# An expert layer's tokens gathered by indirect DMA from a table in DRAM instead of by TensorE with 0/1 matrices

## Chip, cores and metric

One core of one Trainium2 chip runs the whole program, four transformer layers, in one launch. The metric is the device time of one execution in microseconds (us); of several runs the median is given. PE is TensorE, DVE is VectorE, ACT is ScalarE, POOL is GpSimd and SP is SyncE, which in this kernel only issues DMAs.

## What is computed

The reference is four layers of attention and feed-forward on x of 4 x 256 x 256, float32. The change touches one of the eight parts, the feed-forward of the second layer, which the code calls layer 3: a mixture of 128 experts of which 48 are kept, with top-8 routing and at most 96 tokens an expert. Cut to what matters:

```
x = hidden_states.reshape(-1, 256)                 # 1024 tokens
probs = softmax(where(old_to_new == -1, -inf, x @ gate_weight.T))
top_v, top_i = top_k(probs, 8);  top_v /= sum(top_v)
flat_e = old_to_new[top_i].reshape(-1);  tok = repeat(arange(T), 8)
pos = position of each (token, expert) pair among the tokens of that expert
xb[flat_e, min(pos, 96)] = x[tok]                  # 48 experts x 96 slots x 256
g, u = split(einsum('ech,eoh->eco', xb[:, :96], gate_up_proj))
out = einsum('eci,ehi->ech', silu(g) * u, down_proj)
y = out[flat_e, min(pos, 95)];  w = top_v * (pos < 96)
final[tok] += y * w
```

## The kernel before

Float32 values are carried as two fp16 numbers, a high part and what is left, so most products are three matmuls (`mm3`: high by high, high by low, low by high). The slots of the 48 experts are worked on in 12 groups (`QUADS`) of 4 experts (`QUAD`). The 4 x 96 = 384 slots of a group (`QS`) are three chunks (`CHUNKS`) of 128. The 1024 tokens lie as 8 tiles (`NT`) of 128 partitions, the 256 features as 2 halves (`KT`).

Every engine has an instruction stream of its own, written out by hand in the order in which it runs, and waits on semaphores (`s3_...`). For a group q the steps are these:

- DVE's `one_hot(q)` (L1906 to L1917) compares each token's slot number with the numbers 1 to 96: six instructions make `hot`, 128 tokens x 8 tiles x 384 slots of 0 and 1, three chunks. There are two buffers of it.
- SP's `turn_chunks(q)` (L551) turns each chunk by one DMA transpose into `hot_t`, slots on partitions, and `expert_load` (L541) brings the weights of four experts, two groups ahead.
- PE's `gather(q)` (L973) multiplies the tokens `x16` (high and low, 128 x 128 blocks) by `hot`: 32 matmuls of 384 columns in two halves of 16, one for each half of the features. ACT's `gather_high` copies a half out of PSUM as fp16, DVE's `gather_low` (L1875) subtracts to get the low part; together they are `xe`, the group's tokens with features on partitions. Between the halves stands `slot_weights(q)` (L963), 24 small matmuls that pick each slot's routing weight from `wsplit` with the same 0/1 matrices.
- PE's `gate_up(q)` (L994), 48 matmuls; ACT's silu, DVE's product with it (L1936), ACT's rounding and DVE's remainder (L1939) make the hidden values.
- PE's `down(q)` (L1012), 21 matmuls; ACT (L1528) and DVE (L1946) scale the results by the slot's weight into `y16`, high and low, three chunks.
- PE's `combine(q)` (L1034) adds the three chunks to the tokens with `hot_t`, 48 matmuls into four banks of PSUM that gather the sum of all groups; the last group's is `combine_last` (L1041).

PE's stream is: `gather(0)`, `turn_weights`; then for each q `gate_up(q)`, `gather(q+1)`, `down(q)`, `combine(q-1)`; at the end `combine_last`. For q = 0 `map_weights` follows `gate_up(0)`. DVE's stream is: `one_hot(0)`, the router's last part, `new_weights` (it splits the routing weights in high and low), `gather_low(0)`, `one_hot(1)`; then for each q the hidden values, `weights_low(q+1)` (low parts of the next expert weights, L1903), `gather_low(q+1)`, `y16(q)`, `one_hot(q+2)`. SP's stream for each q is `turn_chunks(q)`, then the loads for group q+2. POOL splits the first four experts' weights (`experts3`, L612) and has nothing more to do in this loop.

Of the kernel before, what the change touches and what calls it, by code (L numbers as in the profile page):

```python
# [15 lines left out]
F32 = mybir.dt.float32  # L16
F16 = mybir.dt.float16
I16 = mybir.dt.int16
I32 = mybir.dt.int32
ALU = mybir.AluOpType  # L20
# [4 lines left out]
P = 128  # L25
# [94 lines left out]
def build(nc, w_blocks, w_experts, w_router, w_attn, x_in, ctxt, tok_ids, mask, g_all, l2_bias_rows, l2_bias_v,  # L120
          l4_gate, o2n_col, o2n_row, k_sel, k_rope, k_ident, k_ident16, k_tri, k_iota, k_slot, k_pick, out):
    ctx = ExitStack()
    with ctx:
# [3 lines left out]
        def sem(name):  # L127
# [46 lines left out]
        wsplit = sb("wsplit", [P, NT, P], F16)  # L174
# [94 lines left out]
        slot_no = sb("slot_no", [P, CAP])  # L269
        pick3 = sb("pick3", [P, CHUNKS, 2])  # L270
        w_slot = sb("w_slot", [P, 2, CHUNKS])
# [3 lines left out]
        x16 = [sel[:, a * NT * D:(a + 1) * NT * D].rearrange("p (t d) -> p t d", t=NT) for a in range(2)]  # L275
        hot = [ag[:, 3 * b * T:3 * (b + 1) * T].rearrange("p (c t s) -> p c t s", c=CHUNKS, t=NT) for b in range(2)]
        hot_t = [ag[:, (6 + 3 * b) * T:(9 + 3 * b) * T].rearrange("p (c t) -> p c t", c=CHUNKS) for b in range(2)]
        xe = [ag[:, 12 * T + 4 * b * QS:12 * T + 4 * (b + 1) * QS].rearrange("p (a k s) -> p a k s", a=2, k=KT)
              for b in range(2)]
# [113 lines left out]
        s3_g = sem("s3_g")  # L393
        s3_gh = sem("s3_gh")
        s3_gl = sem("s3_gl")
# [10 lines left out]
        s3_half = sem("s3_half")  # L406
# [57 lines left out]
        def _(sp):  # L464
# [86 lines left out]
            def turn_chunks(q):  # L551
                for c in range(CHUNKS):
                    sp.wait_ge(s3_hot, q * CHUNKS + c + 1)
                    if q > 1:
                        sp.wait_ge(s3_c, q - 1)
                    sp.dma_start(hot_t[q % 2][:, c, :].rearrange("p (k t) -> p k t", k=NT),
                                 hot[q % 2][:, c, :, :].rearrange("p t s -> p (t s)"),
                                 transpose=True).then_inc(s3_hot_t[q % 2], 16)

# [21 lines left out]
        def _(pool):  # L581
# [30 lines left out]
            def experts3():  # L612

                for e in range(QUAD):
# [8 lines left out]
                    nc.gpsimd.tensor_tensor(lo, w, hi, ALU.subtract).then_inc(we_first, 1)  # L623

# [37 lines left out]
            def attention4():  # L662
# [89 lines left out]
                pool.wait_ge(s3_c, QUADS)  # L752
# [52 lines left out]
        def _(pe):  # L805
# [32 lines left out]
            def transpose_weights(l):  # L838
                f = SELECTED.index(l)
                pe.wait_ge(s_ws, f + 1)  # L840
                for i in range(NT):
                    m = nc.tensor.transpose(bank16[6][:, i * P:(i + 1) * P], wsplit[:, i, :], ident16[:, :])
# [114 lines left out]
            def experts3():  # L957
# [3 lines left out]
                pe.wait_ge(s3_x, 1)  # L961

                def slot_weights(q):  # L963
                    for c in range(CHUNKS):
                        e = QUAD * q + c
                        o = QS + 4 * CHUNKS * (q % 2) + 4 * c
# [1548 lines left out]
```

## Time and profile before

| | |
|---|---|
| time, median of 3 runs (lowest, highest) | 1544.91 us (1544.19, 1546.87) |
| the profiled execution: its time, its span | 1549.23 us, 1547.4 us |
| busy share of the span: PE, DVE, ACT, POOL | 85%, 77%, 49%, 46% |
| chain that ended last, share by engine | PE 52%, DVE 26%, POOL 9%, ACT 5% |
| of that chain: gather L985, combine L1025 (both banks) | 4%, 4% |

The span is the time from the first to the last instruction that the profiler recorded. The shares are means over eight parts with different limits, so they don't say what bounds layer 3's experts; the loop over the groups lies between about 714 and 909 us of the span and has to be read by itself. The chain that ended last goes back from the last instruction to what released it, step by step; it shows the piece of work that each moment of the end waited for.

### The profile page before, as it was taken

How to read it: one execution, taken by the hardware profiler on the slowest of the kernel's cores; microseconds unless marked ns; L12 is line 12 of the kernel's file. 1: busy time of each engine (PE TensorE's matmuls, PEld its weight loads, DVE VectorE, ACT ScalarE, POOL GpSimd, SP SyncE). 2: the span in 40 equal slices, each digit the busy share in tenths (PEclk: the TensorE clock that was granted, in tenths of full speed). 3: DMA queues.
4: the chain of work that ended last, by engine and by line, in shares of the span. 5: the costliest groups of instructions: out<-in, count | busy, mean ns of one | idle time of the engine just before them, and what ended most of it. 6: DMA issues, size and time to landing. Idle time of an engine off the chain costs nothing.

```text
span 1547.4 us, 31113 instructions
## 1 busy us (share of the span) xinstructions
PE 1315.8 (85%) x11705; PEld 808.4 (52%) x11705; DVE 1197.0 (77%) x2376; ACT 757.0 (49%) x1455; POOL 719.0 (46%) x692
## 2 busy tenths in 40 slices
PE   4778999999987999966999974788888879993798
PEld 2444565555653233234778763456556655662465
DVE  7857878777768999978776738788889857658785
ACT  4432222222226998844343414899889933331332
POOL 4434666676601005001000033989988846773262
PEclk9979999999996555568999976555555569996899
DMA  6121111111004999961565532999989911110010
GB/s 217 33 76 31 42 50 51 46 46 51 25 20 78 182 176 173 180 124 27 140 159 130 117 96 46 145 148 158 150 148 154 138 50 57 52 52 31 11 32 28
DMA packets 365008, 141.88 MB, mean 92 GB/s; under 512 B 346576, under 2 KB 347088, under 8 KB 364112
## 3 DMA queue, kind: packets, MB, share of 16 engines
q1 hardware_dynamic: 363584, 136.55, 43.6%
q10 hardware_dynamic: 1296, 3.62, 0.7%
q8 instruction: 81, 1.33, 0.4%
q14 instruction: 47, 0.39, 0.1%
HBM read 54.13 MB, written 1.05 MB: 36 GB/s over the span
## 4 chain that ended last, share of the span: by engine, by line
PE 52%; DVE 26%; POOL 9%; ACT 5%; issue 4%; DMA 4%; SPq 1%; POOLq 0%; ACTq 0%; DVEq 0%
PE s_all L811 31%; DVE small L2164 7%; PE bank L811 6%; PE s_all L985 4%; POOL c_hi L724 3%; PE s_all L1025 2%; POOL c_lo L724 2%; PE bank L1025 2%; DVE xn L1739 2%; PE s_all L1200 2%; POOL c_hi L722 2%; DVE small L2167 1%; DVE stats L1728 1%; PE s_all L823 1%; PE s_all L913 1%
## 5 line engine op out<-in xcount | busy, mean ns | idle before, releaser
L588 POOL TENSOR_TENSOR w_hi<-w_in,ws_col 128x768 f16<-128x768 f32 (+1 forms) x76 | 109.4, 1440 | 279.0 <-PE bank L811 263.1
L811 PE MATMUL s_all<-xt_hi,w_hi 128*128 128x512 f16 x576 | 172.8, 382 | 17.9 <-DVE ffbuf L1978 7.1
L1980 DVE TENSOR_TENSOR hid_lo<-ffbuf,hid_hi 128x512 f16<-128x512 f32 x80 | 142.3, 1779 | 56.4 <-ACT hid_hi L1435 56.4
L589 POOL TENSOR_SCALAR w_in<-w_in 128x768 f32<-128x768 f32 (+1 forms) x76 | 183.1, 2409 | 0.0
L811 PE MATMUL s_all<-xt_lo,w_hi 128*128 128x512 f16 x576 | 172.6, 381 | 0.0
L811 PE MATMUL s_all<-xt_hi,w_lo 128*128 128x512 f16 x576 | 172.3, 381 | 0.0
L1435 ACT ACTIVATE hid_hi<-ffbuf 128x512 f16<-128x512 f32 x80 | 50.4, 630 | 247.8 <-DVE ffbuf L1978 247.8
L2164 DVE TENSOR_REDUCE small<-s_all 128x1 f32<-128x1024 f32 x128 | 155.6, 1215 | 12.8 <-PE s_all L1200 12.8
L1578 ACT ACTIVATE ag<-s_all,small 128x1024 int16<-128x1024 f32 x128 | 154.1, 1204 | 19.0 <-DVE small L2167 9.4
L1200 PE MATMUL s_all<-ag 32*128 32x512 f16 x256 | 131.4, 616 | 7.7 <-ACT ag L1578 2.8
L592 POOL TENSOR_TENSOR w_lo<-w_in,w_hi 128x768 f16<-128x768 f32 (+1 forms) x76 | 125.7, 1654 | 6.3
L1641 ACT ACTIVATE ag<-ffbuf,small 128x256 f32<-128x256 f32 x256 | 115.8, 507 | 4.7 <-POOL c_lo L724 2.8
L1259 PE MATMUL s_all<-ag 32*128 32x256 f16 x512 | 91.5, 401 | 24.0 <-DVE small L2247 14.0
L2247 DVE CUSTOM_DVE_ANT_0 ffbuf<-s_all,ffbuf 128x256 f32<-128x256 f32 x256 | 97.0, 416 | 4.0 <-ACT ag L1641 4.0
L1306 PE MATMUL s_all<-sel,ag 32*128 32x256 f16 x256 | 77.2, 403 | 26.1 <-DMA sel<-ag 6.7
L2015 DVE TENSOR_TENSOR hid_lo<-ffbuf,hid_hi 128x512 f16<-128x512 f32 x72 | 73.9, 1027 | 29.9 <-ACT hid_hi L1465 29.6
L811 PEld LDWEIGHTS s_all<-xt_hi,w_lo 128*128 128x128 f16 x576 | 56.7, 98 | 68.9 <-issue 1.6
L811 PEld LDWEIGHTS s_all<-xt_lo,w_hi 128*128 128x128 f16 x576 | 56.6, 98 | 69.0 <-issue 1.7
L811 PE MATMUL s_all<-w_hi,hid_hi 128*128 128x256 f16 (+3 forms) x346 | 89.9, 274 | 3.1 <-DVE hid_lo L2015 3.1
L2009 DVE SCALAR_TENSOR_TENSOR ffbuf<-s_all,ffbuf 128x512 f32<-128x512 f32 x72 | 49.6, 689 | 53.3 <-ACT ffbuf L1458 53.0
L2241 DVE TENSOR_REDUCE small<-s_all 128x2 f32<-128x512 f32 x128 | 87.2, 681 | 4.4 <-PE s_all L1259 4.3
L811 PE MATMUL s_all<-w_hi,hid_lo 128*128 128x256 f16 (+3 forms) x346 | 89.6, 273 | 0.0
(381 smaller groups left out, 3214.1 us busy)
## 6 DMA issues: line engine op xcount, KB each, us to landing
w_in<-in_w_blocks SPq DMA_DIRECT2D x76, 384.0 KB, 3.0
w_in<-in_w_experts SPq DMA_DIRECT2D x48, 320.0 KB, 3.9
region<-in_w_attn SPq DMA_DIRECT2D x4, 512.0 KB, 10.7
ag<-ag SPq DMA_TRANSPOSE x102, 3.3
sel<-in_k_sel ACTq DMA_DIRECT2D x1, 1280.0 KB, 6.4
x<-in_x_in SPq DMA_DIRECT2D x1, 1024.0 KB, 4.8
region<-in_ctxt SPq DMA_DIRECT2D x1, 1024.0 KB, 9.5
ffbuf<-in_mask ACTq DMA_DIRECT2D x1, 1024.0 KB, 4.9
```

Source lines behind the costliest of these rows:

```text
L588: nc.gpsimd.tensor_tensor(hi, w, ws_col[:, 0:1].broadcast_to([P, used]), ALU.mult).then_inc(s_g, 1)
L589: nc.gpsimd.tensor_scalar(w, w, WS, None, ALU.mult).then_inc(s_g, 1)
L592: nc.gpsimd.tensor_tensor(lo, w, hi, ALU.subtract).then_inc(w_split, 1)
L811: m = nc.tensor.matmul(outp, lhs, rhs, start=(first and n == 0), stop=(last and n == len(steps) - 1), skip_group_check=True)
L1200: m = nc.tensor.matmul(bank[2 * (n % S2_BUFS) + h][:, :], turned[s][0][r:r + 32, i * P:(i + 1) * P], turned[s][1][r:r + 32, h * HALF:(h + ...
L1259: return nc.tensor.matmul(bank[2 * (n % 2) + h][:, a_ * S:(a_ + 1) * S], q_t[r:r + 32, i * P:(i + 1) * P], (k_t, ak_t)[a_][r:r + 32, b * S ...
L1578: nc.scalar.activation(p2[n % P2_BUFS], s2[n % S2_BUFS], ACT.Exp, bias=small[:, 1, s * L2_UNITS + v:s * L2_UNITS + v + 1], scale=scale_g[s ...
L1641: m = nc.scalar.activation(p4[n % P4_BUFS][:, h, :], masked[:, n % 2, h, :], ACT.Exp, bias=small[:, 1, c:c + 1], scale=1.0)
L1980: nc.vector.tensor_tensor(hid_lo[:, h, :], hid[:, h, :], hid_hi[:, h, :], ALU.subtract).then_inc(s_hl, 1)
L2164: nc.vector.tensor_reduce(small[:, 0, c:c + 1], s2[(g * L2_UNITS + v) % S2_BUFS], AX.X, ALU.max).then_inc(G[2, "chain"], 1)
L2241: nc.vector.tensor_reduce(small[:, 0, c + 32:c + 34], s2_all[:, 2 * (n % 2):2 * (n % 2) + 2, S:2 * S], AX.X, ALU.max)
L2247: m = nc.vector.tensor_tensor_reduce(out=masked[:, n % 2, h, :], in0=bank[2 * (n % 2) + h][:, 0:S], in1=mask_sb[:, b, q, :], scale=1.0, sc ...
```

## The change

The tokens of a group no longer come from PE. SP writes the table `rows` once, 1024 rows of 512 fp16 (the 256 high and the 256 low parts of a token), to DRAM. A number `token` (0 to 127, a small new input) and the tile's offset are put as a third field into `wsplit`, so that the small matmuls `slots` also give each slot's token number. DVE writes these numbers to `slot_idx` as integers (`slot_rows`), POOL gathers 128 rows for each chunk by an indirect DMA into `x_rows`, and SP turns each chunk of 128 x 512 by a DMA transpose into `xe` (`turn_rows`), two groups ahead of `gate_up`. `gather`, `gather_high` and `gather_low` are gone. `hot` has three buffers instead of two, since it is needed earlier; `x16`, `xe` and others change place in SBUF, and `down` writes banks 2 and 3 instead of 0 and 1. The routing weights of a slot are picked two groups ahead too, so `w_slot` has four places.

```diff
+            def write_rows():
+                for a, done in enumerate((s3_xh, s3_x)):
+                    sp.wait_ge(done, 1)
+                    sp.dma_start(rows.rearrange("(t p) (a d) -> a p t d", p=P, a=2)[a], x16[a]).then_inc(s3_table, 16)
+
+            def turn_rows(q):
+
+                sp.wait_ge(s3_rows, 16 * CHUNKS * (q + 1))
+                if q > 1:
+                    sp.wait_ge(s3_u, q - 1)
+                if q:
+                    sp.wait_ge(s3_xe, 16 * CHUNKS * q)
+                for c in range(CHUNKS):
+                    sp.dma_start(xe[q % 2][:, :, :, c * P:(c + 1) * P].rearrange("p a k s -> p (a k) s"),
+                                 x_rows[q % 2 * CHUNKS + c], transpose=True).then_inc(s3_xe, 16)
...
+            write_rows()
+            for q in range(2):
+                turn_rows(q)
             for q in range(QUADS):
                 turn_chunks(q)
                 for e in range(QUAD * (q + 2), min(QUAD * (q + 3), KEPT)):
                     expert_load(e)
+                if q + 2 < QUADS:
+                    turn_rows(q + 2)
...
+                for q in range(QUADS):
+                    pool.wait_ge(s3_idx, q + 1)
+                    if q:
+                        pool.wait_ge(s3_rows, 16 * CHUNKS * q)
+                    else:
+                        pool.wait_ge(s3_table, 32)
+                    if q > 1:
+                        pool.wait_ge(s3_xe, 16 * CHUNKS * (q - 1))
+                    for c in range(CHUNKS):
+                        nc.gpsimd.indirect_dma_start(
+                            out=x_rows[q % 2 * CHUNKS + c], out_offset=None, in_=rows,
+                            in_offset=bass.IndirectOffsetOnAxis(ap=slot_idx[:, q % 2, c:c + 1], axis=0)
+                        ).then_inc(s3_rows, 16)
...
                 def gate_up(q):
-                    pe.wait_ge(s3_gl, 2 * q + 2)
+                    pe.wait_ge(s3_xe, 16 * CHUNKS * (q + 1))
                     if q:
-                        pe.wait_ge(s3_yl, CHUNKS * q)
                         pe.wait_ge(we_lo, QUAD * q)
                     else:
                         pe.wait_ge(we_first, QUAD)
+                        pe.wait_ge(s3_idx, 2)
...
-                gather(0)
+                for q in range(2):
+                    pe.wait_ge(s3_hot, CHUNKS * (q + 1))
+                    slots(q, q, QS, 2, 3).then_inc(s3_slot, 1)
                 turn_weights()
+                map_weights()
                 for q in range(QUADS):
+                    if q:
+                        pe.wait_ge(s3_hid, q)
+                        if q > 1:
+                            pe.wait_ge(s3_ws, min(q + 2, QUADS))
+                        if q + 2 < QUADS:
+                            pe.wait_ge(s3_hot, CHUNKS * (q + 3))
+                            slots(q + 2, q % 2, QS, 0, 3)
+                        if q == 1:
+                            slots(1, 1, QS + 6 * CHUNKS, 0, 2)
+                            slots(2, 1, QS + 10 * CHUNKS, 0, 2)
                     gate_up(q)
                     if q == 0:
-                        map_weights()
-                    if q + 1 < QUADS:
-                        gather(q + 1)
-                    if q == 0:
+                        pe.wait_ge(s3_w, 1)
+                        slots(0, 3, 0, 0, 2)
+                        pe.wait_ge(s3_hot, CHUNKS * 3)
+                        slots(2, 2, 0, 2, 3).then_inc(s3_slot, 1)
...
-                    down(q)
-                    if q:
+                    else:
                         combine(q - 1)
+                    down(q)
                 combine_last(QUADS - 1)
...
+                for t in range(NT):
+                    m = nc.vector.tensor_scalar(wsplit[:, t, 2 * 64:3 * 64], zeros16[:, 0:64], token[:, 0:1], float(P * t),
+                                                ALU.add, ALU.add)
+                link(m)
                 one_hot(0)
+                dve.wait_ge(s3_slot, 1)
+                slot_rows(0, 0, QS, 2)
                 router(3, 3)
+                one_hot(1)
+                dve.wait_ge(s3_slot, 2)
+                slot_rows(1, 1, QS, 2)
                 new_weights()
-                gather_low(0)
-                one_hot(1)
+                one_hot(2)
...
-                    if q + 2 < QUADS:
-                        one_hot(q + 2)
+                    if q + 3 < QUADS:
+                        one_hot(q + 3)
```

PE's instructions of one group in the middle of the loop, before: the combine of one group, then gate and up (first matmul reads `ag`, where `xe` lies), the gather (L985) with the slot weights (L969) between its halves, and the first of `down`.

```order
L1025 MATMUL s_all<-ffbuf,ag 128x256 [waits s3_hot_t1,s3_yl]
L1025 MATMUL s_all<-ffbuf,ag 128x256 x7
L1025 MATMUL bank<-ffbuf,ag 128x256 x8
L811 MATMUL s_all<-ag,region 96x96 [waits we_lo,s3_yl,s3_gl]
L811 MATMUL s_all<-ag,region 96x96 x47
L985 MATMUL s_all<-ag,sel 128x384 [waits s3_hot,s3_gl,s3_ws]
L985 MATMUL s_all<-ag,sel 128x384 x15
L969 MATMUL s_all<-wsplit,ag 128x4 x24
L985 MATMUL s_all<-ag,sel 128x384 [waits s3_gl]
L985 MATMUL s_all<-ag,sel 128x384 x15
L811 MATMUL s_all<-region,hid_hi 96x256 [waits s3_hl]
```

The same place now: the last matmul of `down`, the slots of the group two ahead (L1010), the start of gate and up (now L852, which has 48 matmuls as before), the combine (now L1049) and the first of the next `down`.

```order
L852 MATMUL s_all<-region,hid_lo 64x256
L1010 MATMUL s_all<-wsplit,ag 128x6 [waits s3_hot,s3_ws,s3_hid]
L1010 MATMUL s_all<-wsplit,ag 128x6 x23
L852 MATMUL s_all<-sel,w_hi 96x96 [waits we_lo,s3_xe]
L852 MATMUL s_all<-sel,w_hi 96x96 x3
...
L1049 MATMUL s_all<-ffbuf,ag 128x256 [waits s3_hot_t1,s3_yl]
L1049 MATMUL s_all<-ffbuf,ag 128x256 x7
L1049 MATMUL bank<-ffbuf,ag 128x256 x8
...
L852 MATMUL s_all<-w_hi,hid_hi 96x256 [waits s3_hl]
```

The combine of the group before has moved from behind `down` to ahead of it, the gather is gone, and in its stead the first instruction of a turn waits for `s3_hot`, DVE's `one_hot` of the group two ahead.

DVE's instructions of one turn of the loop now, q = 3: hidden values (L1964, L1969) with the copy of the token numbers (L1905) between, the slot weights (L1912 to L1916), the low parts of the next weights (L1925), the scaled results (L1984) and `one_hot(q+3)` (L1936).

```order
L1964 SCALAR_TENSOR_TENSOR ffbuf<-s_all,ffbuf 96x384 [waits s3_hh,s3_silu]
L1905 CAST slot_idx<-s_all 128x3
L1969 TENSOR_TENSOR hid_lo<-ffbuf,hid_hi 96x384 [waits s3_hh]
L1912 TENSOR_TENSOR w_pair<-s_all,pick 128x6 [waits s3_ws]
L1913 TENSOR_REDUCE w_slot<-w_pair 128x3 [waits s_v]
L1914 TENSOR_TENSOR w_pair<-s_all,pick 128x6 [waits s_v]
L1916 TENSOR_TENSOR w_slot<-w_slot,w_pair 128x3 [waits s_v] x2
L1925 SCALAR_TENSOR_TENSOR w_lo<-w_in,w_hi 128x640 [waits we_hi] x4
L1984 SCALAR_TENSOR_TENSOR ffbuf<-s_all,w_slot,ffbuf 128x256 [waits s3_yh] x3
L1936 TENSOR_TENSOR ag<-cwt 128x8x96 [waits s3_hot_t0]
L1936 TENSOR_TENSOR ag<-cwt 128x8x32
```

`one_hot` stands where it stood, last in the turn and behind the scaled results; it is for the group three ahead instead of two, and it waits for the transposes of its buffer, no longer for PE's gather.

DVE's start of the stage before:

```order
L1915 TENSOR_TENSOR ag<-cwt,slot_no 128x8x96 [waits s_v]
...
L1836 TENSOR_TENSOR region<-region 128x1024 [waits m_old,s_rexp]
L1840 TENSOR_REDUCE small<-region 128x8 [waits s_v]
...
L1871 TENSOR_TENSOR region<-region 128x1024 [waits s_v]
L1878 TENSOR_TENSOR ag<-s_all,ag 128x384 [waits s3_gh] x2
L1915 TENSOR_TENSOR ag<-cwt,slot_no 128x8x96
```

And now, with the eight new instructions of the third field (L1943) ahead, and the router's last part (L1863 to L1871) and the split of the weights (L1898) between the `one_hot`s (L1936):

```order
L1943 TENSOR_SCALAR wsplit<-zeros,token 128x64 [waits s_v]
L1943 TENSOR_SCALAR wsplit<-zeros,token 128x64 x7
L1936 TENSOR_TENSOR ag<-cwt 128x8x96 [waits s_v]
...
L1905 CAST slot_idx<-s_all 128x3 [waits s3_slot]
L1863 TENSOR_TENSOR region<-region 128x1024 [waits m_old,s_rexp]
...
L1871 TENSOR_TENSOR region<-region,small 128x1024 [waits s_v]
L1936 TENSOR_TENSOR ag<-cwt 128x8x96 [waits s_v]
...
L1905 CAST slot_idx<-s_all 128x3 [waits s3_slot]
L1897 CAST region<-region 128x1024
L1898 TENSOR_TENSOR region<-region 128x1024 [waits s_v]
```

Two `one_hot`s and two waits for PE's `slots` (`s3_slot`) now stand ahead of the split weights, where one `one_hot` and no such wait stood.

## Rows read from the trace of the kernel before

**Rows 1.** Chain that ended last, 815 to 836 us; columns: start us, us, what.

```profile
817.18 2.16 PE s_all L811 x48
819.34 2.60 PE s_all L985 x16
821.94 0.58 PE s_all L969 x24
822.52 2.62 PE s_all L985 x16
825.14 1.55 PE s_all L811 x21
826.69 0.98 PE s_all L1025 x8
```

**Rows 2.** Busy time by window, one group; columns: window, length, engines' us, PEclk, DMA, GB/s.

```profile
core 0: us, PE busy (x) PEld busy (x) DVE busy (x) ACT busy (x) POOL busy (x), PEclk, DMA share, GB/s
804.27:819.12 14.85, 14.85 (x177) 11.67 (x175) 10.77 (x22) 5.70 (x11) 0.00 (x0) 1.00 0.55 142
```

**Rows 3.** Timeline behind `down`; columns: start us, us, engine, line, operation, idle before.

```profile
809.96 0.29 PEld L811 LDWEIGHTS s_all<-region,hid_hi 96*96 96x96 f16 x2
...
813.62 3.69 DVE L1915 TENSOR_TENSOR ag<-cwt,slot_no 128x768 f16<-128x768 f32 x6
```

**Rows 4.** Timeline of the start of the stage, 714 to 728 us.

```profile
714.25 3.70 DVE L1915 TENSOR_TENSOR ag<-cwt,slot_no 128x768 f16<-128x768 f32 x6
...
717.86 1.22 DVE L1836 TENSOR_TENSOR region<-region 128x1024 f32<-128x1024 f32 x1
...
718.09 6.99 PE L985 MATMUL s_all<-ag,sel 128*128 128x384 f16 x32 [4.55 <-DVE ag L1915]
...
722.80 1.22 DVE L1871 TENSOR_TENSOR region<-region 128x1024 f16<-128x1024 f32 x1
...
724.92 0.61 PE L874 MATMUL s_all<-ident,region 128*128 128x128 f16 x8
...
726.26 0.38 PE L811 MATMUL s_all<-ag,w_hi 128*96 128x96 f16 x4 [0.28 <-DVE ag L1878]
...
726.93 1.02 ACT L1507 ACTIVATE region<-bank 128x1024 f16<-128x1024 f16 x1
```

**Rows 5.** Timeline of PE, gate and up of group 1.

```profile
740.84 3.21 PE L811 MATMUL s_all<-ag,region 128*96 128x96 f16 x48 [1.91 <-issue]
```

**Rows 6.** Busy time by window around two waits of PE; columns as in rows 2.

```profile
741.00:743.00 2.00, 2.00 (x38) 2.00 (x37) 2.00 (x4) 0.00 (x0) 0.00 (x0) 0.73 1.24 249
743.00:746.00 3.00, 2.56 (x21) 1.72 (x20) 2.15 (x5) 1.29 (x3) 0.00 (x0) 0.61 0.74 27
895.00:898.00 3.00, 2.07 (x18) 1.20 (x19) 0.55 (x1) 0.29 (x1) 0.00 (x0) 0.59 0.91 182
898.00:902.00 4.00, 4.00 (x22) 2.67 (x19) 1.45 (x3) 2.82 (x5) 1.77 (x1) 0.50 0.89 339
902.00:904.00 2.00, 2.00 (x19) 1.70 (x18) 0.00 (x0) 0.00 (x0) 1.97 (x1) 0.91 0.03 14
```

**Rows 7.** Chain that ended last, the end of the loop; columns as in rows 1.

```profile
891.46 2.17 PE s_all L811 x48
...
894.18 0.56 DVE ffbuf L1936
...
895.93 3.07 PE s_all L811 x21
...
905.99 2.63 PE s_all L1025 x24
```

**Rows 8.** DMA issues, 718 to 912 us; columns: names, queue, count, KB each, us to landing.

```profile
w_in<-in_w_experts SPq DMA_DIRECT2D x40, 320.0 KB, 3.9
...
ag<-ag SPq DMA_TRANSPOSE x35, 3.3
```

**Rows 9.** Groups by line, POOL, 600 to 910 us; after the bar: busy us, mean ns.

```profile
L698 POOL TENSOR_TENSOR region<-region,gate 128x2048 f32<-128x2048 f32 x1 | 3.7, 3747 | 165.0 <-ACT gate L1702 165.0
```

**Rows 10.** Timeline of SP's queue, the transposes of one group.

```profile
802.40 4.01 SPq L556 DMA_TRANSPOSE ag<-ag  x3
```

More of the change, by code:

```diff
@@ L274, in build @@
         key3 = cwt[:, 0:2 * NT * KEPT].bitcast(F32).rearrange("p (t e) -> p t e", t=NT)
[L275 to L279, printed above, removed]
+        x16 = [c[:, :, :].rearrange("p k t -> p (k t)").rearrange("p (t d) -> p t d", t=NT) for c in (c_hi, c_lo)]
+        rows = nc.dram_tensor("rows", (T, 2 * D), F16, kind="Internal").ap()
+        hot = [ag[:, 3 * b * T:3 * (b + 1) * T].rearrange("p (c t s) -> p c t s", c=CHUNKS, t=NT) for b in range(3)]
+        hot_t = [ag[:, (9 + 3 * b) * T:(12 + 3 * b) * T].rearrange("p (c t) -> p c t", c=CHUNKS) for b in range(2)]
+        xe = [sel[:, 4 * b * QS:4 * (b + 1) * QS].rearrange("p (a k s) -> p a k s", a=2, k=KT) for b in range(2)]
+        o = 8 * QS
+        x_rows = [sel[:, o + n * 2 * D:o + (n + 1) * 2 * D] for n in range(4)] + \
+                 [ag[:, 15 * T + n * 2 * D:15 * T + (n + 1) * 2 * D] for n in range(2)]
         silu3 = [ffbuf[0:INTER3, b * QS:(b + 1) * QS] for b in range(2)]
@@ L841, in transpose_weights @@
                 for i in range(NT):
-                    m = nc.tensor.transpose(bank16[6][:, i * P:(i + 1) * P], wsplit[:, i, :], ident16[:, :])
+                    m = nc.tensor.transpose(bank16[6][:, i * P:(i + 1) * P], wsplit[:, i, 0:P], ident16[:, :])
                 m.then_inc(s_cwt_ps, 1)
@@ L1014, in down @@
                     for c in (0, 2, 1):
+                        if q == 0 and c == 0:
+                            pe.wait_ge(s3_idx, 3)
+                        if q == 0 and c == 1:
+                            pe.wait_ge(s3_ws, 1)
                         for j, s0, s1 in DOWN_PIECES[c]:
@@ L1064, in experts3 @@
                                              skip_group_check=True)
+                    else:
+                        combine(q - 1)
                     down(q)
-                    if q:
-                        combine(q - 1)
                 combine_last(QUADS - 1)
@@ L1487, in experts3 @@
             def experts3():
-                def gather_high(q):
-                    for k in range(KT):
-                        act.wait_ge(s3_g, 2 * q + k + 1)
-                        if q > 1:
-                            act.wait_ge(s3_u, q - 1)
-                        nc.scalar.activation(xe[q % 2][:, 0, k, :], bank[2 + k][:, 0:QS], ACT.Copy).then_inc(s3_gh, 1)
                 def weights_high(q):
@@ L1937, in experts3 @@
                                                    in1=silu3[q % 2], op0=ALU.mult, op1=ALU.mult).then_inc(s3_hid, 1)
+                    if q and q + 2 < QUADS:
+                        slot_rows(q + 2, q % 2, QS, 6)
                     dve.wait_ge(s3_hh, q + 1)
```

134 lines of the change are left out of this document (59 added, 75 removed).

## The prediction

> **What bounds the kernel now.** I first read the chain that ended last over layer 3's expert loop. Group after group it stays on PE: gate and up 2.16 us, the gather in two halves of 2.60 and 2.62, the slot weights 0.58, down 1.55, then the combine from 826.69 until the next gate and up, one period after 817.18, so 5.34 [rows 1]. That is 14.85 us, and the busy times of one group say the same: PE 14.85 of 14.85 us at full clock, DVE 10.77, ACT 5.70, the DMA engines 0.55 [rows 2]. So PE sets the group, the change removes 5.2 us of it, and the question is what sets the group then.
>
> For that I read the timeline behind `down`. Its first weights load at 809.96; DVE's `one_hot`, which comes behind the last result of `down`, begins at 813.62 and lasts 3.69, to 817.31 [rows 3]. From the start of `down` to the end of `one_hot` that is 7.35 us. Before, nobody waits for it: PE meanwhile does the combine and the next gate and up, and comes to the gather that reads these 0/1 matrices at 819.34 [rows 1], 2.0 us after they are done.
>
> **The change, part by part.**
>
> *Removed from PE*: 2.60 + 2.62 a group. Removed from ACT and DVE: two copies and two subtractions a group; neither engine sets the group, so they count nothing.
>
> *The new loop.* The order of the instructions shows the point. Before, PE's order was gate and up, gather, `down`, combine of the group before. Now it is `slots(q+2)`, gate and up, combine(q-1), `down`. `slots(q+2)` waits for `one_hot(q+2)`, which DVE makes at the end of its turn q-1, behind the results of `down(q-1)`. So down, one_hot, slots, gate and up, combine and the next down stand in one ring, and no other group's work fills it. Its length from rows: 7.35 [rows 3], 0.14 from DVE's end to PE's start (the first gather, 717.95 to 718.09 [rows 4]), slots 0.58, gate and up 2.16, combine 5.34 [rows 1]: **15.6 us**, against 14.85 before. PE has 9.6 us of work in it and stands idle 7.35 + 0.14 - 1.55 = 5.9 us at one stretch in each group.
>
> *The clock.* In group 1 of the kernel before PE waits 1.91 us in front of gate and up, which then takes 3.21 instead of 2.16 [rows 5]. The granted clock tells why: mean 0.73 over 741 to 743 and 0.61 over 743 to 746 [rows 6]. Counted as full and half (2.4 and 1.2 GHz) that is 2 x 0.27 x 2 + 2 x 0.39 x 3 = 3.4 us at half, and it is over by some 4.5 us after the restart at 740.84. At the end of the loop PE waits from 893.63 to 895.93 [rows 7]; the means 0.59, 0.50 and 0.91 put half clock from 895.5 to 902.4 [rows 6], so 6.4 us of work after the restart. Waits of about 2 us were followed by half clock both times; the new wait is 5.9 us in every group. I therefore charge each group with 3.2 to 6.4 us of work at half clock, which costs half of it: 1.6 to 3.2. I take 2.0, nearer the shorter, since a restart with gate and up is most like group 1. The group becomes **17.6 us** (17.2 to 18.8).
>
> *The gathers on GpSimd and the new transposes.* The trace has no DMA issued by GpSimd. From below, a gather of 128 rows costs a small part of an expert load, which is 3.9 us to landing for 320 KB [rows 8]; from above, each holds GpSimd as long as its longest instruction of this stage, 3.75 us [rows 9], so 11.2 for three, and lands 3.9 later: 15. They start when DVE has written the row numbers, some 1.5 us behind gate and up of q, and are needed two groups later, about 33 us on; nearer is `one_hot(q+4)`, for which SP's queue must have come past them (SP: chunks of q, expert loads, rows of q+2, chunks of q+1), about 26 us on. SP's three transposes of half the old size take some 2 to 4 us (three of full size: 4.01 to issue [rows 10], 3.3 to landing [rows 8]), the chunks behind them up to 8. 15 + 4 + 8 is 27, just about covered; the lower ends easily. So they count nothing; the cover is the two groups of distance. The DMA engines rise from 0.55 of 14.85 us [rows 2], 8.2 us, by half a chunk transposition and 0.4 MB: an estimated 12 us of 17.6. The Trainium skill (VectorE: DVE Perf Modes, The three transpose paths) puts a 128x128 block by DMA at 1309 ns: the twelve new blocks would be an estimated 15.7 us a group, one behind the other. The trace disagrees: the 24 blocks of three chunks were issued in 4.01 us [rows 10], and the loop ran such a set every 14.85 us beside the loads.
>
> *The table.* Two stores of 0.5 MB wait for work that DVE does ahead of `one_hot(0)`, long before the first gather; nothing.
>
> *The start.* Before: `one_hot(0)` from 714.25, gate and up of group 0 from 726.26 [rows 4], at full clock to 728.42. Now eight small DVE instructions and one more load on ACT's queue stand ahead: 1.1 us (0.5 to 1.6, by judgement). Then one_hot 3.70; slots, 1.65 with two hops and the copy of the numbers (the 24 matmuls of 0.58 [rows 1], twice that at half clock); the router's last part and the split weights, 717.86 to 724.02 [rows 4], 6.16; one_hot(1) 3.70 and its slots 1.65 now stand between them. That ends at 714.25 + 1.1 + 3.70 + 1.65 + 6.16 + 3.70 + 1.65 = 732.2. PE's turn of the weights (two rows of 0.61), ACT's two copies of 1.02 [rows 4], the map (an estimated 0.6) and hops: 736.3, and all of this is now ahead of gate and up of group 0, which a cold PE needs 3.2 (as in group 1) to 4.3 (twice 2.16) for, I take 3.8. It ends at 740.1: **+11.6**, 3 either way. The first gather has from 720.7 to 736.3 and is hidden.
>
> *Groups 0 and 1.* From the end of gate and up 0: hidden values 2.3 and a hop, 2.5 [rows 7]; DVE's turn behind them, 9.3 (its 10.77 of [rows 2] less two subtractions and two hidden products of about 0.55 each [rows 7], with 0.7 of waits), one_hot(3) in it; then 72 slot matmuls at half clock 3.2 (three times 0.58, nearly doubled) and gate and up 3.6: 18.6, before 15.6 (728.42 to 740.84 + 3.21 = 744.05 [rows 5]): **+3.0**. The next: 17.6 + 0.3 for two more slot weights against 15.9 (four groups of 14.85 back from 819.34, 759.94, less 744.05): **+2.0**.
>
> *The rest.* Groups 2 to 8: 7 x (17.6 - 14.85) = **+19.2**. Behind them no one_hot is left: 5.34 + 1.55 + 2.16 = 9.05 instead of 14.85, twice, and half a us of half clock left over: **-11.1**. At the end, before, from 893.63 to the first half's last matmul at 908.62, 15.0 [rows 7]; now 5.34 + 3.66 (down's start to its last results, where one_hot begins in [rows 3]) + 0.15 + 2.63 = 11.8: **-3.2**.
>
> Sum: 11.6 + 3.0 + 2.0 + 19.2 - 11.1 - 3.2 = **+21.5 us** on the profiled execution's 1549.2, 1570.7. That execution is 4.3 over the median of the runs, so the forecast is **1567 us**.
>
> **The rivals.**
>
> *The clock holds.* For it: the fall took a while in group 1, where the first 2 us after the restart still have a mean of 0.73. Against it: waits of 2 us sufficed, these are 5.9. Then groups 2 to 8 cost 7 x 0.75 = 5.3, the start 10.0, groups 0 and 1 nothing, the rest -11.6 and -3.2: about 1545, no change that the runs could tell (a measurement of this kernel separates 0.2%, 3 us). Chance 0.07.
>
> *The ring is open, so faster.* If something that I read as a wait doesn't hold PE, that is if one_hot's matrices are there within the 1.55 us that `down` takes, instead of 7.35, DVE would set the group: 10.77 less two subtractions of 0.55 is 9.7, with some 1.4 us of waits 11.1. Eight groups at -3.75 are -30, with +12.6 at the start and -14 behind: 1514. The order speaks against it. Chance 0.08.
>
> *The gathers are late.* DVE is busy 9.7 of 17.6 us, leaving 7.9 free. If GpSimd, while it makes a gather's descriptors, gets on only when DVE is still, and needs the upper 11.2 us, a group takes 9.7 + 11.2 = 21: 8 x 3.4 more, **1594**. It decides from 7.9 us of undisturbed GpSimd time a group. The Trainium skill (GPSIMD Engine Reference, 8. Key points) says that GpSimd shares its SBUF interfaces with VectorE and contends with instructions of two SBUF inputs, and DMA: Bandwidth & Descriptors (SWDGE vs HWDGE vs iDMA) that GpSimd writes its descriptors into SBUF; no run here shows either. Chance 0.10.
>
> **How the numbers follow.** The ring with half clock has 0.75; its own range, from 17.2 to 18.8 a group and 3 us either way at the start, is 1561 to 1578. The range given reaches down to the rival that the clock holds and up towards late gathers: 1545 to 1585, with the open ring and most of the late gathers left out. Faster by over 0.2%: 0.09, the open ring and a little of the held clock. Within 0.2%: 0.06. Slower: 0.85.
>
> **What would show it.** Right: PE idle about 5.9 us in each of groups 2 to 8, the wait put down to DVE's one_hot; the clock at 0.5 for 3 to 6 us of each; gate and up 3 us or more; a group of 17 to 19 us; PE's last two groups near 9. Wrong: slots that start while DVE is still in one_hot's instructions of that group; PE waiting for transposed rows; a full clock throughout.

## The result and the profile after

| | before | after |
|---|---|---|
| median of the runs (lowest, highest) | 1545.89 us (1544.19, 1549.19), 4 runs | 1569.10 us (1566.85, 1571.19), 4 runs |
| the profiled execution, its span | 1549.23 us, 1547.4 us | 1570.91 us, 1569.1 us |
| ratio of the runs, 95% interval | | 1.0147, 1.0122 to 1.0173 |

The change makes the kernel slower by 1.5%: 1569.1 us where 1567 was forecast, and +21.7 us between the two profiled executions where the sum gave +21.5. The table sets the terms of that sum beside the two traces. The last column is the difference of the stretch after to the stretch before; PE's ends are starts plus lengths of its rows.

| stretch | before, us | after, us | forecast | measured |
|---|---|---|---|---|
| up to the slot numbers (`cwt`) | 714.25 | 718.28 | 0 | +4.0 |
| from there to the end of gate and up 0 | 14.4 | 25.4 | +11.6 | +11.0 |
| to the end of gate and up 1 | 15.4 | 17.2 | +3.0 | +1.8 |
| to the end of gate and up 2 | 15.9 | 18.4 | +2.0 | +2.5 |
| to the end of gate and up 9 | 104.0 | 121.3 | +19.2 | +17.3 |
| to the end of gate and up 11 | 29.7 | 18.2 | -11.1 | -11.6 |
| to the first half's last combine | 15.0 | 16.9 | -3.2 | +1.9 |
| behind it | | | 0 | -5.3 |

The first and the last line lie outside the stage. Of the 4.0 us, 2.6 stand already at the layer's normalisation, and the rest goes with PE's router, at a granted clock of 0.50 and 0.69 where it had 1.00. In the eleven runs below, whose kernels differ from the change only behind this point, the stage starts between 714.64 (e9) and 721.67 us (e6), so two single traces can't put the 4.0 us down to the change. At the other end layer 4's first products met a full clock after the change and a mean of 0.63 before. Within the stage the change costs 23.0 us.

Two groups of the middle of the loop, busy time by window with the columns of [rows 2]:

```profile
827.40:844.59 17.19, 11.57 (x142) 10.34 (x143) 9.81 (x21) 4.83 (x9) 3.34 (x3) 0.80 0.78 169
844.59:861.71 17.12, 11.50 (x141) 10.31 (x142) 9.81 (x21) 4.83 (x9) 3.35 (x3) 0.80 0.76 169
```

PE's time in a group fell from 14.85 to 11.5 us, DVE's from 10.77 to 9.81, and the group rose from 14.85 to 17.1: nothing is busy throughout any more. The timeline of one group shows the ring, row by row:

```profile
854.38 0.27 PE L852 MATMUL s_all<-w_hi,hid_hi 96*96 96x256 f16 x1
...
855.80 0.84 ACT L1554 ACTIVATE ffbuf<-s_all,w_slot 128x256 f16<-128x256 f32 x2 [2.35 <-PE s_all L852]
...
857.88 3.69 DVE L1936 TENSOR_TENSOR ag<-cwt 128x768 f16<-128x768 f32 x6
...
861.71 0.78 PE L1010 MATMUL s_all<-wsplit,ag 128*128 128x6 f16 x24 [5.62 <-DVE ag L1936]
862.35 4.05 PE L852 MATMUL s_all<-sel,region 128*96 128x96 f16 x48
866.21 1.07 PE L1049 MATMUL s_all<-ffbuf,ag 128*128 128x256 f16 x8
```

`down` starts at 854.38, its results are scaled, `one_hot` ends at 861.57, `slots` start 0.14 later after PE has waited 5.62 us; gate and up takes 4.05 us, against 2.32 before when counted in the same way, to the end of its last matmul, and the combine follows. From `down`'s first matmul to the end of `one_hot` it is 7.19 us; [rows 3] count 7.35 from `down`'s first weight load, which was 0.16 ahead of its first matmul (810.12). The granted clock of the group before, in steps of 2 us:

```profile
842.00:844.00 2.00, 0.00 (x0) 0.00 (x0) 2.00 (x5) 0.00 (x0) 0.00 (x0) 0.59 0.41 95
844.00:846.00 2.00, 1.41 (x34) 1.44 (x35) 0.44 (x1) 0.00 (x0) 0.00 (x0) 0.50 0.56 113
846.00:848.00 2.00, 2.00 (x28) 2.00 (x27) 0.00 (x0) 0.00 (x0) 0.00 (x0) 0.50 1.34 73
848.00:850.00 2.00, 2.00 (x24) 1.90 (x23) 0.17 (x1) 0.49 (x1) 0.00 (x0) 0.70 0.83 175
850.00:852.00 2.00, 2.00 (x21) 1.78 (x20) 1.41 (x6) 1.58 (x3) 0.97 (x2) 1.00 0.81 154
```

The clock falls while PE still waits, and slots, gate and up and the start of the combine run at 1.2 GHz: some 4.6 us, which costs up to 2.3, with nothing but the wait ahead of it.

GpSimd's three gathers of a group, from its timeline:

```profile
850.73 0.94 POOL L661 DMA_INDIRECT sel<-rows,slot_idx  x1 [13.24 <-DVE slot_idx L1905]
851.97 0.94 POOL L661 DMA_INDIRECT sel<-rows,slot_idx  x1 [0.30 <-issue]
853.22 1.47 POOL L661 DMA_INDIRECT sel<-rows,slot_idx  x1 [0.30 <-issue]
```

A gather of 128 rows holds GpSimd 0.94 to 1.47 us, three of them 4.0 us, and it waits 13 us between groups. The start, from the timelines of four engines, against [rows 4]:

```profile
718.28 1.26 DVE L1943 TENSOR_SCALAR wsplit<-zeros,token 128x64 f16<-128x64 f16 x8
719.58 3.70 DVE L1936 TENSOR_TENSOR ag<-cwt 128x768 f16<-128x768 f32 x6
...
724.65 2.00 POOL L661 DMA_INDIRECT sel<-rows,slot_idx  x1 [117.34 <-DVE slot_idx L1905]
...
728.47 3.70 DVE L1936 TENSOR_TENSOR ag<-cwt 128x768 f16<-128x768 f32 x6
...
731.04 9.10 SPq L580 DMA_TRANSPOSE sel<-sel  x4
...
739.06 0.22 PE L924 MATMUL bank<-region 128*128 128x48 f16 x1 [2.03 <-ACT region L1534]
```

Two `one_hot`s, with `slots` and the router's last part between them, now lie ahead of PE's map at 739.06, and gate and up of group 0 follows at 739.70. The end of the loop, from the chain that ended last, against [rows 7]:

```profile
904.50 4.85 DMA ag<-rows,slot_idx
...
909.37 1.20 SPq L580
...
913.28 1.26 SPq L563
...
916.01 4.43 DMA ag<-ag
...
920.58 1.61 PE s_all L1049 x8
...
931.32 4.35 PE s_all L1049 x24
```

Here the chain leaves PE: the last group's gather lands at 909.35, SP transposes its rows first and only then issues the chunks of the last two groups, and combine(10) waits for these chunks until 920.58 (1.86 us) and runs partly at half clock, 7.07 us where a combine in the groups before takes 5.41. The last combine waits 2.12 us for its scaled results, as the sum had it, and is slow behind that wait too: 4.35 us against 2.63.

### The profile page after: what moved, and what is told of

It is laid out like the page before. It is cut to its first block and busy times, and to the rows that moved or that the text cites. A ratio compares the mean times of both kernels' runs of the same rounds, so it can differ in the third digit from the quotient of the medians.

```text
span 1569.1 us, 30527 instructions
## 1 busy us (share of the span) xinstructions
PE 1276.0 (81%) x11392; PEld 791.3 (50%) x11392; DVE 1188.6 (76%) x2372; ACT 745.9 (48%) x1431; POOL 757.3 (48%) x728
## 5 line engine op out<-in xcount | busy, mean ns | idle before, releaser
L852 PE MATMUL s_all<-xt_hi,w_hi 128*128 128x512 f16 x576 | 173.6, 383 | 17.7 <-DVE ffbuf L2017 7.1
L852 PE MATMUL s_all<-xt_hi,w_lo 128*128 128x512 f16 x576 | 173.1, 382 | 0.0
L852 PE MATMUL s_all<-xt_lo,w_hi 128*128 128x512 f16 x576 | 173.0, 382 | 0.0
L661 POOL DMA_INDIRECT sel<-rows,slot_idx x24 | 26.3, 1096 | 255.3 <-DVE slot_idx L1905 239.3
L2054 DVE TENSOR_TENSOR hid_lo<-ffbuf,hid_hi 128x512 f16<-128x512 f32 x72 | 73.9, 1026 | 29.8 <-ACT hid_hi L1500 29.7
L852 PE MATMUL s_all<-w_hi,hid_hi 128*128 128x256 f16 (+3 forms) x346 | 89.9, 274 | 2.7 <-DVE hid_lo L2054 2.3
L852 PEld LDWEIGHTS s_all<-xt_lo,w_hi 128*128 128x128 f16 x576 | 56.7, 99 | 69.5 <-issue 2.5
L852 PEld LDWEIGHTS s_all<-xt_hi,w_lo 128*128 128x128 f16 x576 | 56.7, 98 | 69.1 <-issue 2.0
```

What stands on the lines that cost most here:

```text
L852: m = nc.tensor.matmul(outp, lhs, rhs, start=(first and n == 0), stop=(last and n == len(steps) - 1), skip_group_check=True)
```

## The experiments

Each ratio is against runs of the kernel before on the same chip; the change has 1.0147. A difference of 0.0010 is 1.5 us. "DVE's turn" is one pass of its loop.

**e1, one_hot earlier.** In DVE's loop:

```diff
+                    if q + 3 < QUADS:
+                        one_hot(q + 3)
                     if q + 1 < QUADS:
                         weights_low(q + 1)
...
-                    if q + 3 < QUADS:
-                        one_hot(q + 3)
```

Expected: 

> DVE's one_hot(q+3) moved from behind the scaled results of down(q) to ahead of the low parts of the next weights. If the ring of down, one_hot, slots, gate and up, combine sets the group, it is open now: after gate and up come 2.2 us of hidden values, 0.85 of slot weights, 3.7 of one_hot, 3.0 of weights, so PE waits about 2.3 us for the weights and the group falls from 17.1 us to 12 (DVE's 9.8 busy and its waits), or to 13.5 if the next thing late is SP's queue (rows of q+1 ahead of the chunks of q, which one_hot(q+3) waits for). Seven or eight groups at 3.6 to 5.1 less: 1530 to 1543 us. If the gathers set the group, nothing changes: 1569.

Measured: 1587.83 us, ratio 1.0251 (1.0219 to 1.0283), slower still. DVE's timeline, and SP's ahead of it:

```profile
798.87 3.84 SPq L580 DMA_TRANSPOSE sel<-sel  x3
802.81 4.66 SPq L563 DMA_TRANSPOSE ag<-ag  x3
...
811.29 3.70 DVE L1936 TENSOR_TENSOR ag<-cwt 128x768 f16<-128x768 f32 x6 [5.58 <-DMA ag<-ag]
```

The ring was opened at one place and closed at another. `one_hot(q+3)` overwrites the buffer of group q, so it waits for that group's chunk transposes, which stand on SP behind the rows of q+1 and the weight loads, and the loads wait for `weights_low`, which now comes behind `one_hot`. The wait is a DMA's, 5.58 us here and 39.4 in seven groups, and the group 18.0 to 20.8 us. I had priced SP's queue at 13.5 without the loads in it.

**e2, chunks first on SP.**

```diff
+            turn_chunks(0)
             for q in range(2):
                 turn_rows(q)
             for q in range(QUADS):
-                turn_chunks(q)
+                if q + 1 < QUADS:
+                    turn_chunks(q + 1)
```

Expected: 

> SP issues the chunk transposes of group q+1 ahead of the loads and of the rows of group q+2, all else as in the change. If SP's queue matters only at the end, where combine(10) waited 1.86 us for its chunks and then ran at half clock, 2 to 5 us less: 1564 to 1567. If late transposes also hold the groups in the middle, over 10 us less.

Measured: 1568.30 us, ratio 1.0115 (1.0092 to 1.0139): about 5 us less than the change, though the intervals touch. PE's wait of 5.62 us in the middle groups stands as it was. At the end the wait in front of combine(10) is gone, but one of 2.10 us for the rows of group 11 has come in front of its gate and up; from the last `slots` to the first half's last combine it is 37.9 us instead of 39.8. So SP's order costs at the end only, as long as `one_hot` is late, and there some 2 us; whether the other 3 are more than the spread of the runs stays open.

**e3, PE kept busy.** Ahead of the wait for `one_hot`:

```diff
                         if q + 2 < QUADS:
+                            for i in range(25):
+                                nc.tensor.matmul(bank[4 + i % 4][:, :], zeros16[:, 0:P], zeros16[:, :], start=False,
+                                                 stop=False, skip_group_check=True)
                             pe.wait_ge(s3_hot, CHUNKS * (q + 3))
```

Expected: 

> 25 matmuls of 512 columns of zeros, added to the sums, fill PE's wait of 5.6 us ahead of the slots in groups 1 to 9. If half clock after the wait costs what gate and up shows (about 1.7 to 1.9 us of 17.1), the group falls to 15.4, near the 15.6 of the ring at full clock, and the time by 9 times 1.8, so 16: about 1553. If gate and up is slow for another cause (weight loads, DMA traffic), the time stays at 1569 or rises a little.

Measured: 1555.37 us, ratio 1.0033 (1.0017 to 1.0049), 17.6 us less than the change. PE's timeline:

```profile
805.61 0.76 PE L1010 MATMUL s_all<-wsplit,ag 128*128 128x6 f16 x24
...
820.88 0.76 PE L1010 MATMUL s_all<-wsplit,ag 128*128 128x6 f16 x24
821.50 2.34 PE L852 MATMUL s_all<-sel,region 128*96 128x96 f16 x48
```

The group is 15.27 us (the ring's 15.6 forecast), gate and up 2.34 instead of 4.05: more work on PE makes the kernel faster. The zeros take 5.57 us and end at 820.85, just behind the end of `one_hot` at 820.82, so PE is busy throughout and the ring has its length at full clock. The half clock is worth 1.8 us a group, and the rest of the loss against 14.85 is the ring itself.

**e4 and e7, the gathers doubled**, in the order of the change (e4) and with e2's order on SP (e7):

```diff
-                    for c in range(CHUNKS):
+                    spare = (c_hi, c_lo)[q % 2][:, :, :].rearrange("p k t -> p (k t)")
+                    for n in range(2 * CHUNKS):
+                        c = n // 2
                         nc.gpsimd.indirect_dma_start(
-                            out=x_rows[q % 2 * CHUNKS + c], out_offset=None, in_=rows,
+                            out=(spare[:, c * 2 * D:(c + 1) * 2 * D], x_rows[q % 2 * CHUNKS + c])[n % 2], out_offset=None, in_=rows,
...
```

Expected of e4: 

> Each indirect gather is issued twice, once into an unused buffer: GpSimd's share of a group goes from 3.4 to 7 us and the rows land about 4 us later. If the gathers are hidden by the two groups of distance, the middle doesn't change and only the end moves by up to 4 us, where SP takes the rows ahead of the last chunks: 1569 to 1574. If they set the group or disturb DVE, each of nine groups takes 3.5 us more: about 1600.

Measured: 1599.58 us, ratio 1.0333 (1.0312 to 1.0354). After that:

Expected of e7: 

> The doubled gathers of e4 with the SP order of e2. If e4's 30 us came only through SP's queue (late rows, chunks behind them, one_hot waiting for the chunks), they go: 1564 to 1570, as e2. If GpSimd's work slows DVE or the rows themselves come too late for gate and up, most of the 30 us stay: over 1585.

Measured: 1596.09 us, ratio 1.0304 (1.0264 to 1.0345), 29 us over e2. Both times the cheap reading failed: the gathers were not hidden when doubled, and SP's queue was not the way. The timelines of e7 show another place:

```profile
847.62 0.38 PE L856 MATMUL s_all<-region,hid_hi 96*96 96x256 f16 x2
...
849.07 0.95 POOL L665 DMA_INDIRECT c_lo<-rows,slot_idx  x1 [0.30 <-issue]
850.32 0.95 POOL L665 DMA_INDIRECT ag<-rows,slot_idx  x1 [0.30 <-issue]
...
850.74 0.47 ACT L1558 ACTIVATE ffbuf<-s_all,w_slot 128x256 f16<-128x256 f32 x1 [4.68 <-PE s_all L856]
...
852.19 0.84 ACT L1558 ACTIVATE ffbuf<-s_all,w_slot 128x256 f16<-128x256 f32 x2 [0.98 <-remote]
```

ACT takes `down`'s results 3.12 us after its first matmul, where the change has 1.42 (854.38 to 855.80), then stops once more. That makes `one_hot` 2.4 us later, PE's wait 8.0 instead of 5.6 and the group 20.1. DVE's own instructions are not longer: `one_hot` 3.69 us, the low parts of the weights 3.02, as in the change. Six gathers now follow one another without a pause, and the last three run while `down` is handed to ACT; in the change the third ends 0.3 us behind `down`'s start.

**e8, the spare gathers elsewhere**: as e7, but the three spare ones behind the real ones, each set after

```diff
+                        if n == CHUNKS and q > 1:
+                            pool.wait_ge(s3_yl, CHUNKS * (q - 1))
```

Expected: 

> The three spare gathers of e7 are issued apart from the real ones: for groups 2 to 9 only when the scaled results of the group two before are done, so none of them runs while down's results are handed from PE to ACT. The trace of e7 shows that handover 3.1 us after down's first matmul (1.4 in the changed kernel), ending with GpSimd's last gathers, and nothing else longer. If it is this coincidence that costs, the time falls back near e2's, 1564 to 1572. If six gathers a group cost wherever they stand, it stays near e7's ratio, about 1593.

Measured: 1569.78 us, ratio 1.0143 (1.0107 to 1.0179), 4 us over e2 instead of 29. The handover is 1.42 us again, from `down` at 835.05:

```profile
835.05 0.38 PE L860 MATMUL s_all<-region,hid_hi 96*96 96x256 f16 x2
836.47 0.84 ACT L1562 ACTIVATE ffbuf<-s_all,w_slot 128x256 f16<-128x256 f32 x2 [2.33 <-PE s_all L860]
...
851.13 1.11 POOL L669 DMA_INDIRECT sel<-rows,slot_idx  x1 [8.03 <-DMA sel<-ag]
851.92 0.28 PE L860 MATMUL s_all<-w_hi,hid_hi 96*96 96x256 f16 x1
852.55 1.17 POOL L669 DMA_INDIRECT sel<-rows,slot_idx  x1 [0.30 <-issue]
853.35 1.64 ACT L1562 ACTIVATE ffbuf<-s_all,w_slot 128x256 f16<-128x256 f32 x3 [2.33 <-PE s_all L860]
```

So six gathers a group cost little where they stand apart in two threes. That the coincidence with the handover is what cost, this trace does not bear out: in the next group the real gathers run right through the handover, and it takes 1.43 us all the same. In other groups it was late by 0.5 us (817.87) or its second piece by 0.9 (800.48), never by the 1.3 to 3.6 us of the middle groups of e4 and e7, where six gathers follow one another without a pause. Which of the two delays ACT, and by what way, no run here shows.

**e5, e1 and e2 together.** Expected: 

> The two edits of e1 and e2 together: one_hot(q+3) ahead of the low parts of the weights, and the chunks of q+1 ahead of loads and rows on SP. If e1 failed only because one_hot(q+3) then waited for the chunk transposes that stand behind loads and rows, that wait of 5 us is gone and DVE sets the group: 12.0 to 13.0 us, the end 5 us shorter; 9 groups at 4 to 5 less than 17.1 give 1523 to 1535, faster than both kernels. If the transposes or gathers themselves are too slow for a group of 12 us, one_hot or PE goes on waiting for a DMA and the group stays over 15.

Measured: 1537.40 us, ratio 0.9924 (0.9897 to 0.9950): faster than before by 0.8%, than the change by 2.2%. One group, and PE's wait in front of gate and up:

```profile
823.62:837.26 13.64, 11.36 (x142) 10.14 (x142) 9.72 (x22) 5.05 (x9) 3.08 (x3) 0.87 1.02 215
```

```profile
837.26 3.82 PE L854 MATMUL s_all<-sel,region 128*96 128x96 f16 x48 [2.20 <-DVE region L1927]
```

The wait for the chunks is gone. The group is 13.64 us, over the 12 to 13 forecast, because behind 2.2 us of waiting for the weights' low parts the granted clock is 0.55: gate and up takes 3.82 us instead of 2.3. That the two edits together gain 34 us where one alone loses 16 shows two rings that share `one_hot`.

**e6, slots behind gate and up**, with e2's order on SP; on PE:

```diff
-                            pe.wait_ge(s3_hot, CHUNKS * (q + 3))
-                            slots(q + 2, q % 2, QS, 0, 3)
...
                     gate_up(q)
+                    if q and q + 2 < QUADS:
+                        pe.wait_ge(s3_hot, CHUNKS * (q + 3))
...
+                        slots(q + 2, 3, D, 0, 3).then_inc(s3_slot, 1)
```

Expected: 

> Only PE's order is changed against e2 (slots(q+2) behind gate_up(q) instead of ahead of it, in bank 3): DVE's one_hot stays at the end of its turn. Gate and up then runs inside the wait, so the ring is 7.35 + 0.14 + 0.58 + 5.33 = 13.4 us at full clock, with PE idle 3.6 us in it; 13.4 to 15 with half clock behind the wait. 9 groups at 2 to 3.7 less than 17.1, end as in e2: 1531 to 1546. If the ring is not what sets the group, as e2: 1565.

Measured: 1550.76 us, ratio 1.0010 (0.9990 to 1.0031), 16 us under e2 but 5 over the expected range.

```profile
819.08 0.80 PE L1012 MATMUL s_all<-wsplit,ag 128*128 128x6 f16 x24 [3.25 <-DVE ag L1938]
834.94 0.76 PE L1012 MATMUL s_all<-wsplit,ag 128*128 128x6 f16 x24 [3.25 <-DVE ag L1938]
```

The wait fell to 3.25 us as the ring says (3.6), but the groups are 14.7 and 15.9 us, on average 15.2 (in an execution of 1557.49 us, above the median): with waits this short PE's work still ran partly at 1.2 GHz (mean clock 0.86 and 0.80) and took 12.0 us instead of 9.6, more than I had allowed for.

**e9, the ring open.** Chunks first on SP; on DVE `one_hot(q+3)` between the low parts of the weights and the scaled results; on PE, in `combine(q)`:

```diff
                             m = add_tile(q, c, i)
+                        if c == 0 and q + 3 < QUADS:
+                            pe.wait_ge(s3_silu, q + 2)
+                            pe.wait_ge(s3_hot, CHUNKS * (q + 4))
...
+                            slots(q + 3, 0, QS, 0, 3).then_inc(s3_slot, 1)
```

Expected: 

> Every link of the ring is moved out of it: DVE makes one_hot(q+3) behind the low parts of the weights and ahead of the scaled results, PE does slots(q+2) behind the first chunk of combine(q-1) (in bank 0), SP issues chunks ahead of loads and rows. Gate and up of q+1 then follows down(q) at once, and neither weights (6.4 us behind gate and up) nor one_hot (10.1) holds it; DVE sets the group with 9.8 busy and about 1 us of waits: 10.8 to 11.5 us, PE's waits near 1 us, the clock full. Against e5's 13.6 that is 2.1 to 2.8 less in some 9 groups: 19 to 25 us, 1512 to 1520. If half clock or a late DMA holds it, it comes out near e5, 1530 or over.

Measured: 1533.48 us, ratio 0.9909 (0.9880 to 0.9938), runs from 1523.5 to 1539.2. It is the fastest kernel with the full computation: 0.9% under before, 2.3% under the change. The forecast of 1512 to 1520 was missed; its other branch, a half clock or a late DMA at 1530 or over, holds. PE's busy time over ten groups, and PE's waits in them (us in total, times, longest), in the profiled execution, the fastest of the six:

```profile
760.00:880.00 120.00, 101.54 (x1357) 89.14 (x1359) 87.16 (x183) 46.92 (x84) 29.13 (x29) 0.94 1.07 234
```

```profile
PE s_all L854 <- DMA sel<-ag: 12.6, 5, 4.2
PE s_all L1051 <- DVE ffbuf L1990: 4.0, 4, 1.6
PE s_all L854 <- DMA sel<-sel: 1.6, 3, 0.7
```

The group is 12.5 us on average from the second `down` (757.39) to the tenth (857.71), 10.6 to 16.4 in single groups; the clock is 0.94, and what is late now are the transposed rows: 14.2 us in 120. The DMA engines' share is 1.07 of the time (as I read it, a share over 1 means that packets of several queues overlap on an engine), where the change had 0.78.

**e10, smaller loads.**

```diff
-                sp.dma_start(w_in[:, j, 0:EW], w_experts[e]).then_inc(we_land[j], 16)
+                cols = EW if e < 2 * QUAD else EW // 4
+                sp.dma_start(w_in[:, j, 0:cols], w_experts[e][:, 0:cols]).then_inc(we_land[j], 16)
```

Expected: 

> e9 with the weight loads of groups 2 to 11 cut to a quarter of their columns (the rest of the weights is left from earlier groups, so the result of layer 3 is another): 240 KB an expert less on the DMA engines, everything else issued as before. In e9 the DMA share is 1.07 to 1.22 of a group of 11.7 us, and PE waits for transposed rows in four of its groups. If the DMA engines now set the group, these waits go, the group falls to DVE's 10.8 to 11.2 us and the spread of the runs narrows: 6 to 10 us less than e9's 1533, 1523 to 1527. If rows come late for another reason (the length of the chain from slots to transposed rows), the time stays at 1530 to 1536.

Measured: 1524.30 us, ratio 0.9814 (0.9770 to 0.9858), runs from 1511 to 1527. The same two views:

```profile
760.00:880.00 120.00, 103.56 (x1365) 90.58 (x1362) 87.47 (x184) 46.30 (x87) 29.37 (x29) 0.93 0.80 161
```

```profile
PE s_all L855 <- DMA sel<-sel: 10.7, 4, 3.1
PE s_all L855 <- DMA sel<-ag: 0.7, 2, 0.5
```

The time fell, by 9 us in the medians, as the theory of full DMA engines says, but the spread of the runs didn't narrow (15.4 us, 15.7 in e9) and the waits for rows didn't go: 11.4 us are left with a share of 0.80. The two traces can't tell where the 9 us went, since the executions profiled took the same time, 1523.53 us in e9 and 1524.45 here. So the traffic holds a part, though ACT's waits for the weights' loads fell with it, from 14.2 us to 10.4, and that was not tried apart; what holds the rest, the length of the chain from row numbers to transposed rows perhaps, is not shown. In e9 the numbers of one group are there at 804.20 and its gate and up gets the rows at 821.70: gathers, then SP's chunks and loads, then the transposes, 17.5 us.

**e11, row numbers sooner**: e9 with `slots(q+3)` ahead of the combine's first chunk, and DVE's `slot_rows` between the hidden product and its remainder.

Expected: 

> e9 with slots(q+2) ahead of combine(q-1), where PE waits for the scaled results anyway, and DVE's copy of the row numbers between the hidden product and its remainder, where DVE waits for ACT's rounding. The row numbers are ready about 1 us sooner behind gate and up, so the gathers and transposes land 1 us sooner. If the length of the chain from slots to transposed rows is what e9 and e10 still wait for (10 to 14 us in ten groups), about 1 us a group goes: 5 to 9 us less than e9, a ratio of 0.985 to 0.988. If the DMA engines are full, starting sooner brings nothing: 0.991.

Measured: 1542.27 us, ratio 0.9941 (0.9916 to 0.9965), not faster than e9.

```profile
PE s_all L855 <- DMA sel<-ag: 18.4, 4, 6.1
ACT region L1533 <- DMA w_in<-in_w_experts: 16.6, 12, 3.1
```

In this execution the rows are waited for longer, not shorter, and ACT waits 16.6 us for the weights' loads (14.2 in e9). But it is the slowest of nine (1545.60 us) beside e9's fastest of six, and the edit brings PE new waits for ACT's silu, 5.0 us in all. So it shows no gain from sooner row numbers; whether the gathers now meet the loads was not tried apart.

## Why the prediction was right, and where it was off

- **What bounds the kernel, and the ring**: right. The path down, one_hot, slots, gate and up, combine was read from rows of a kernel in which it cost nothing; after the change PE's wait is put down to `one_hot`, 5.62 us where 5.9 was forecast, and the last two groups, which have no `one_hot` behind them, take 9.1 us each as forecast. e3 shows the ring at full clock: 15.27 us for 15.6. e5, e6 and e9, which take links out of it, shorten the group to 13.6, 15.2 and 12.5.
- **The clock**: right in kind, 2.0 a group forecast and 1.8 measured by e3. The group came to 17.1 to 17.5 us, and 18.0 at first, for 17.6. The rival of a held clock is out, and e3 shows what it would have been: 5 us over before, where its sum gave none. One comparison behind it is a little off, though the sum doesn't use it: the 3.21 us of [rows 5] run to the end of the last matmul, the 2.16 beside them only to the next piece's start; counted alike it is 2.32.
- **The open ring**, the rival on the other side: it needed `one_hot` within `down`'s 1.55 us and the order forbade it. Its price of 11.1 us a group and 1514 was not reached by e9 either, where the order was changed: 12.5 and 1533, with 14.2 us of waits for transposed rows in ten groups.
- **Late gathers**: out as told. Its mechanism, GpSimd getting on only while DVE is still, is not there: the gathers at 850.73 to 854.7 ran while DVE worked, two of them beside `weights_low`, which took 3.02 us, and 3.03 at 911.97 with no gather beside it. At most the gathers are a little longer: the third, wholly beside `weights_low`, took 1.47 us where the two ahead of it took 0.94, and in the group where it lay clear of it (764.78) it took 0.95; but one wholly beside it at 747.49 took 0.95 too, so the cause of the half us is not shown. The Trainium skill (GPSIMD Engine Reference, 8. Key points) warns of contention between the two on instructions with two SBUF inputs; no row here shows DVE slowed by it. But the step "they count nothing; the cover is the two groups of distance" was thinner than it read. In the change it did hold, `one_hot` waiting 0.3 us in all for a transpose, and three gathers took 4.0 us, not 11.2; still SP's queue left no room: e1 shows the chunks late as soon as `one_hot` comes sooner, and e4 shows that three more gathers cost 29 us, by a delay of the handover to ACT that I had not thought of and whose cause stays open.
- **The end**: the term that was mis-sized, -3.2 forecast and +1.9 measured. It took PE's rows alone, at full clock; the chunks of the last groups stand behind the last rows on SP's queue, and I had followed that queue only for the middle of the loop. The 5.1 us between them are the wait of 1.86 for these chunks, 1.7 of half clock in combine(10) behind it, and 1.7 in the last combine, behind a wait of 2.1 us that the sum had without charging it with the clock. With the chunks first (e2) some 2 us come back, and the rows are late in their stead; the last combine stays slow there.
- **The small terms**: start +11.0 for +11.6, group 0 +1.8 for +3.0, group 1 +2.5 for +2.0, seven groups +17.3 for +19.2. These and the end nearly cancel, and 4.0 us ahead of the stage and -5.3 behind it did too; the sum's agreement within 0.2 us is luck, that of its large terms is not.

## What to carry to other kernels

Taking work from the busiest engine gains only if nothing else closes a ring through it: before such a change, follow each of its new waits back to the instruction that sets it, in the order of that engine's stream, and add up the loop. Here PE's wait of a few microseconds in each turn was paid for in clock as well, so that a filled wait was faster than an empty one (e3). And where one edit that ought to open a ring makes things worse, look for the second ring that shares the same step before giving the theory up: e1 alone lost 16 us, e2 alone gained about 5, and the two together gained 34 (e5).

## What was not expected of the hardware

In the loop of the change an indirect gather of 128 rows of 1 KB holds GpSimd 0.94 to 1.47 us, with 0.30 between two (2.00 the first of all), and the last of three landed 4.85 us after its issue began. In e4 and e7, where six gathers follow one another without a pause, ACT took `down`'s results late, by 1.7 us and then by another 1.0 in the group shown, while DVE's instructions beside the gathers kept their length; in two threes (e8) most of the delay is gone, even in a group whose gathers run through the handover. And PE's clock was low behind waits of 2.2 us (e5, gate and up 3.82) much as behind those of 5.6.
